# A graph network on one core: gathers without bounds and clearing, and typed messages selected in PE's banks

### Which function is being tuned?

```
h = max(layernorm(x), 0);  x = x + segment_sum(h[src] * w, dst)
h = max(layernorm(x), 0);  x = x + four rounds of { a = segment_sum((h @ W[t].T + b[t])[src], dst); h = GRU(a, h) }   # t: one of 4 edge types
h = max(layernorm(x), 0);  x = x + segment_sum(concat(h[src] @ Wn[node type], attr) @ Wm[edge type], dst)             # 2 node, 3 edge types
h = max(layernorm(x), 0);  x = x + (softmax attention of h over the edges of each destination) + bias
```

### What was edited?

In `gather_rows` the indirect DMAs lose their bound (the register and `oob_is_err=False`), and POOL no longer waits for `s_init`. The memsets of the ring `g` go in `graph_round`, `typed_round` and `logits_round`; in the typed round the memset of `attr` stays and raises `s_init`, for which only SP waits now. In the typed round type 0's messages are summed in one of two banks `p_m` (by chunk parity), DVE selects types 1 and 2 into that bank and scans from it; the tile `msg`, ACT's copy into it and the semaphore of that copy go. The second bank `p_c` goes, so the centering of a chunk waits until ACT has copied the chunk before it. PE's `w_bot` waits for DVE's selections of the chunk before and for the scan of the chunk two before.

```diff
-def gather_rows(nc, pool, table, idx, g, s_init, s_read, s_g, count=ROWS):
-    limit = pool.to_reg(count - 1)
-    pool.wait_ge(s_init, 1)
+def gather_rows(nc, pool, table, idx, g, s_read, s_g):
...
-                in_offset=bass.IndirectOffsetOnAxis(ap=idx[:, 8 * c + j:8 * c + j + 1], axis=0),
-                bounds_check=limit, oob_is_err=False).then_inc(s_g[c % RING], 16)
+                in_offset=bass.IndirectOffsetOnAxis(ap=idx[:, 8 * c + j:8 * c + j + 1], axis=0)).then_inc(s_g[c % RING], 16)
...
-            nc.vector.memset(g[:], 0.0).then_inc(s_init, 1)
...
-        msg = sb("msg", [P, 2, L])
...
-        p_w = [ps(f"p_w{k}") for k in range(3)]
-        p_c = [ps(f"p_c{h}") for h in range(2)]
+        p_m = [ps(f"p_m{h}") for h in range(2)]
+        p_w = [ps(f"p_w{k}") for k in (1, 2)]
+        p_c = ps("p_c")
...
                     for k in range(3):
-                        pe.matmul(p_w[k][:], lhsT=m.w_top[:, k, :], rhs=xo[:, h], start=False, stop=True).then_inc(s_w, 1)
+                        to = p_m[h] if k == 0 else p_w[k - 1]
+                        pe.matmul(to[:], lhsT=m.w_top[:, k, :], rhs=xo[:, h], start=False, stop=True).then_inc(s_w, 1)
...
-                    if not is_below(j - 3, 2):
-                        pe.wait_ge(s_h3, j - 4)
+                    if not is_below(j - 3, 1):
+                        pe.wait_ge(s_h3, j - 3)
...
                     if not is_below(c, 1):
-                        pe.wait_ge(s_m0, c)
                         pe.wait_ge(s_sel, 2 * c)
+                    if not is_below(c, 2):
+                        pe.wait_ge(s_scan, 4 * (c - 1))
...
-                    nc.scalar.copy(msg[:, h], p_w[0][:]).then_inc(s_m0, 1)
...
-            nc.vector.memset(attr[:], 0.0)
-            nc.vector.memset(g[:], 0.0).then_inc(s_init, 1)
+            nc.vector.memset(attr[:], 0.0).then_inc(s_init, 1)
...
-                    dve.wait_ge(s_m0, c + 1)
...
-                        nc.vector.copy_predicated(msg[:, h], mask[:, h, 3 + k], p_w[k][:]).then_inc(s_sel, 1)
+                        nc.vector.copy_predicated(p_m[h][:], mask[:, h, 3 + k], p_w[k - 1][:]).then_inc(s_sel, 1)
```

More of the change, by code:

```diff
@@ L1215, in graph_round @@
             x1T = sb("x1T", [P, 2, L])
-        s_init = sem("init")
         s_tick = sem("tick")
@@ L1273, in _ @@
         def _(pool):
-            gather_rows(nc, pool, m.tab[step], m.lab_i, g, s_init, [(s_t, 1)], s_g)
+            gather_rows(nc, pool, m.tab[step], m.lab_i, g, [(s_t, 1)], s_g)
         @block.tensor
@@ L1477, in typed_round @@
         s_w = sem("transformed")
-        s_m0 = sem("message_begun")
         s_sel = sem("selected")
@@ L1533, in _ @@
         def _(pool):
-            gather_rows(nc, pool, m.h2, m.lab_i, g, s_init, [(s_gs, 1)], s_g)
+            gather_rows(nc, pool, m.h2, m.lab_i, g, [(s_gs, 1)], s_g)
         @block.tensor
@@ L1568, in body @@
                     pe.wait_ge(s_x3, j - 2)
-                    if not is_below(j - 3, 2):
-                        pe.wait_ge(s_h3, j - 4)
+                    if not is_below(j - 3, 1):
+                        pe.wait_ge(s_h3, j - 3)
                     for k in range(4):
-                        mm = pe.matmul(p_c[1 - h][:, k * P:(k + 1) * P], lhsT=x3T[:, 1 - h, k * P:(k + 1) * P], rhs=m.center[:], start=True, stop=True)
+                        mm = pe.matmul(p_c[:, k * P:(k + 1) * P], lhsT=x3T[:, 1 - h, k * P:(k + 1) * P], rhs=m.center[:], start=True, stop=True)
                     mm.then_inc(s_c, 1)
@@ L1576, in body @@
                     if not is_below(c, 1):
-                        pe.wait_ge(s_m0, c)
                         pe.wait_ge(s_sel, 2 * c)
+                    if not is_below(c, 2):
+                        pe.wait_ge(s_scan, 4 * (c - 1))
                     for k in range(3):
-                        pe.matmul(p_w[k][:], lhsT=m.w_bot[:, k, :], rhs=aT[:, o], start=True, stop=False)
+                        to = p_m[o] if k == 0 else p_w[k - 1]
+                        pe.matmul(to[:], lhsT=m.w_bot[:, k, :], rhs=aT[:, o], start=True, stop=False)
             staged(pe, C, 3, body)
@@ L1623, in body @@
                         act.wait_ge(s_h3s[1 - h], landed(j - 5, 1 - h, 1))
-                    nc.scalar.copy(h3[:, 1 - h].rearrange("p j d -> p (j d)"), p_c[1 - h][:]).then_inc(s_h3, 1)
+                    nc.scalar.copy(h3[:, 1 - h].rearrange("p j d -> p (j d)"), p_c[:]).then_inc(s_h3, 1)
             staged(act, C, 3, body)
@@ L1660, in body @@
                     dve.wait_ge(s_sel, 2 * c + 2)
-                    scan_chunk(nc, dve, Chain(dve, s_scan, 4 * c), c, mask[:, h, 0], msg[:, h], tot[:, h], carry)
+                    scan_chunk(nc, dve, Chain(dve, s_scan, 4 * c), c, mask[:, h, 0], p_m[h], tot[:, h], carry)
                     dve.wait_ge(s_xl[h], landed(c, h, 1))
@@ L1721, in _ @@
         def _(pool):
-            gather_rows(nc, pool, m.h3, m.lab_i, g, s_init, [(s_hs, 1)], s_g)
+            gather_rows(nc, pool, m.h3, m.lab_i, g, [(s_hs, 1)], s_g)
         @block.tensor
```

### What does the profiler show before the change?

One profiled execution on the slowest core, in us unless ns is written; L12 is line 12 of the kernel. 1 busy time (PEld: TensorE's weight loads), 2 busy tenths in 40 slices (PEclk: granted clock), 3 DMA queues, 4 the chain that ended last, 5 costly groups with the idle time before them and its releaser, 6 DMA issues. The chain is left out here.

```text
span 6253.4 us, 69919 instructions
## 1 busy us (share of the span) xinstructions
PE 4126.8 (66%) x13088; PEld 2025.5 (32%) x13088; DVE 4263.6 (68%) x6225; ACT 2817.3 (45%) x4941; POOL 4215.3 (67%) x3977
## 2 busy tenths in 40 slices
PE   0019888987777759997997899799968860102221
PEld 0004444444434334443443444344434430001110
DVE  3868888988888857776776777677746554546431
ACT  0346666677776745554554555444433321110000
POOL 2877777753434467776775777677667767774777
PEclk9999999999999979998998999999989985555555
DMA  2986555455454544443443444354445542223331
GB/s 69 297 273 208 197 171 180 157 159 164 150 165 148 160 131 123 120 123 94 123 121 100 119 120 124 105 140 135 137 107 145 148 119 71 75 71 88 103 98 55
DMA packets 701774, 843.23 MB, mean 135 GB/s; under 512 B 183377, under 2 KB 339524, under 8 KB 701646
## 3 DMA queue, kind: packets, MB, share of 16 engines
q1 hardware_dynamic: 554684, 715.49, 35.2%
q0 software_dynamic: 129360, 125.36, 10.0%
q10 hardware_dynamic: 17602, 1.05, 0.2%
HBM read 420.11 MB, written 425.30 MB: 135 GB/s over the span
## 5 line engine op out<-in xcount | busy, mean ns | idle before, releaser
L385 POOL DMA_INDIRECT step_g<-f_rows,lab_i x1568 | 1649.1, 1052 | 604.5 <-issue 476.5
L773 POOL DMA_INDIRECT nd_g<-h_and_label,src_i x392 | 429.9, 1097 | 553.9 <-ACT sgn_t L1007 445.3
L1428 DVE COPY_PREDICATED step_p_m<-step_mask,step_wb 128x512 f32<-128x512 uint8 x588 | 411.9, 701 | 330.7 <-ACT step_wb L1373 300.3
L1334 PE MATMUL step_p_w<-step_gT,wT 128*128 128x512 f32 x1176 | 609.5, 600 | 6.2 <-ACT step_wb L1373 6.2
L749 POOL DMA_INDIRECT nd_xg<-in_x,dst_i x392 | 449.2, 1146 | 235.9 <-issue 119.1
L1982 POOL DMA_INDIRECT out<-attend_o,last_i x392 | 406.4, 1037 | 177.7 <-issue 119.1
L385 POOL DMA_INDIRECT typed_g<-h_rows,lab_i x392 | 405.8, 1035 | 172.1 <-issue 119.1
L764 POOL DMA_INDIRECT h_and_label<-slot,lab_at x392 | 430.9, 1099 | 128.8 <-issue 126.0
L385 POOL DMA_INDIRECT logits_g<-h_rows,lab_i x392 | 412.7, 1053 | 153.0 <-issue 119.1
L1373 ACT ACTIVATE step_wb<-step_p_w,bias 128x512 f32<-128x512 f32 x588 | 400.5, 681 | 131.6 <-PE step_p_w L1334 131.3
L1083 DVE SCALAR_TENSOR_TENSOR nd_pre<-nd_p_n,bias,nd_rg 128x512 f32<-128x512 f32 x392 | 293.4, 748 | 176.1 <-ACT nd_rg L950 150.7
(11 more groups left out here) (275 smaller groups left out, 9941.2 us busy)
## 6 DMA issues: line engine op xcount, KB each, us to landing
f_rows<-nd_ro SPq DMA_DIRECT2D x294, 256.0 KB, 3.9
h_rows<-nd_cen SPq DMA_DIRECT2D x98, 512.0 KB, 3.8
step_mask<-masks SPq DMA_DIRECT2D x392, 128.0 KB
step_fT<-f_turned SPq DMA_DIRECT2D x196, 256.0 KB
f_turned<-step_fn SPq DMA_DIRECT2D x147, 256.0 KB, 2.1
f_rows<-step_rows SPq DMA_DIRECT2D x147, 256.0 KB
h_and_label<-nd_hx SPq DMA_DIRECT2D x49, 528.0 KB
f_rows<-nd_h SPq DMA_DIRECT2D x49, 512.0 KB, 3.0
```

The costliest lines, as they stand in the source:

```text
L385: nc.gpsimd.indirect_dma_start(out=g[:, c % RING, j, :], out_offset=None, in_=table, in_offset=bass.IndirectOffsetOnAxis(ap=idx[:, 8 * c + ...
L773: nc.gpsimd.indirect_dma_start(out=g[:, c % 2, j, :], out_offset=None, in_=m.ht, in_offset=bass.IndirectOffsetOnAxis(ap=m.src_i[:, 8 * c + ...
L1334: pe.matmul(p_w[:], lhsT=m.wT[:, WK + k, :], rhs=gT[:, h], start=True, stop=True).then_inc(s_w, 1)
L1428: nc.vector.copy_predicated(p_m[h][:], mask[:, h, k], wb[:, k - 1]).then_inc(s_sel, 1)
```

### How fast was the old version?

| | us |
|---|---|
| three runs | 6267.4, 6253.86, 6259.91 (median 6259.91) |
| profiled execution, its own time | 6255.21 |
| its span | 6253.4 |
| POOL busy | 4215.3 (67% of the span) |
| DVE busy | 4263.6 (68%) |
| PE busy | 4126.8 (66%) |
| ACT busy | 2817.3 (45%) |

### What was predicted before the run?

POOL's back-to-back gathers were taken to bound the typed and logits rounds, with compute about equal in step 1 and bounding step 3. Only earlier round starts counted, -13.1 us from the 6259.9 median: 6246, own range 6238 to 6254, full range 6110 to 6268.

### Faster or slower?

New time over old: 0.986, so faster.

The changed kernel takes 6176.02 us (median of 4 runs, 6172.1 to 6182.1) against 6263.65 for the kernel before beside it: ratio 0.986, 95% interval 0.985 to 0.988. The profiled span is 6173.5 us against 6253.4, 79.9 less. Rival A happened, at half its price.

A forecast was written before the change was run, and what follows sets the result against it.

The forecast's parts named there:

- Rival A: Gathers by label, all rounds: without the bound each is 0.105 us shorter, 125 us in all, giving 6135; chance 0.30.
- The ring's memset and wait: Start of all six rounds: POOL's first gather comes sooner, 5 x 2.04 + 2.90 = 13.1 us saved.
- The gather without a bound: All 2352 gathers by label: dropping the bound was taken to change nothing, 0 us.
- the ends of -0.42 and +0.11 us: Limits per unchecked gather: 0.42 below from a plain DMA on POOL, 0.11 above from the slowest group of indirect DMAs.
- Steps under rival A: Steps 0 to 2: up to 18 us each until compute takes over at 10.39 per chunk; half taken, 27 together.
- Type 0 in a bank, centered rows in one: Typed round: dropped ACT copy and PE's new waits change nothing, 0 us; for the bank, -1.5 us as the best.
- Rival C: Typed round: earlier selection moves DVE's scaling against gathers; bad side +19 us, giving 6266, chance 0.09; good side -15.

### Why was the prediction right and wrong, point by point?

The range holds the time only because it spans rival A; the forecast's own range, 6238 to 6254, does not, and its mechanism, an unchanged gather, is refuted. A had the mechanism but not the sizes. With 53 ns for its 105, typed and logits give 42 us, the steps gave some 10 beside the memset and the earlier starts are worth 12: 64 of the 88 measured. The rest is about the stretch that went in typed and logits, 8 and 19 us, which A's sum had left out. No line of the prediction gives 6176: that it lies inside the range is owed to the range's width.

- **The ring's memset and wait**, -13.1 us: right. Alone it gave 14; the rows of the two starts give 1.87 and 2.42 us, with the first for steps too 5 x 1.87 + 2.42 = 11.8.
- **The gather without a bound**, "so I take no change: 0 us": the step that failed. It measured -53 ns a gather and 57 us alone. I held the identical instruction with its bound to be the nearest row, but that row says nothing of what the bound costs; between the ends of -0.42 and +0.11 us, with POOL uncovered, zero was no estimate. The lower end was misread besides: the 580 ns are of a plain DMA that writes a whole chunk of 256 KB, 2 KB from each of 128 partitions, not 128 rows of 256 bytes. Rival A named mechanism, rounds and signs, with 105 ns for 53.
- **Steps under rival A**: up to 18 us each, half of it taken, 27 together; they gave 15.4, of which some 6 are the memset's. The bound by compute was read rightly from PE's lag and at 10.39 too low: that was one of 48 spacings that ran from 10.29 to 11.27 us while POOL set them, no floor of the chain; now that compute sets them they are 10.73 on the mean.
- **Type 0 in a bank, centered rows in one**, 0 us: the tail held. From typed's last gather to SP's first transfer of logits it took 31.3 us before and 31.7 now; that POOL's own wait fell from 33.9 to 32.4 is the memset of logits, not the tail. In the changed kernel's steady round PE waited neither for ACT's copy of centered rows nor for the scan. But the claim missed that the gathers of the whole round would change: 9 us alone.
- **Rival C**, stretch in typed from the earlier selection: on its good side, 8 us (mean less median 38 to 18 ns). The new selection added no stretch, as expected: none of the 53 gathers that started beside it took longer. In logits, where I had expected none, the phase moved as well and gave 19.

### What carries over to other kernels?

Leave the bound off an indirect DMA whose indices are known to be in range; before counting the gain, look how far the consumer's last turn stands behind the last gather, since a growing lag swallows it. An operation whose price no row shows needs a run of its own, not the row of its neighbour. Beside back-to-back indirect DMAs keep one input of each DVE instruction in a PE bank, or a shift of half a microsecond can decide over nearly 20 us a round, as it did in logits.

### What did the runs show that was not expected?

Stretch follows a simple law in these traces: a gather that starts while DVE runs a scaling, product or selection with two buffer inputs takes longer by what is left of that instruction, less 0.13 us (48 gathers of logits before: 0.122 to 0.131; 226 beside the changed kernel's step selections: 0.117 to 0.140), beside a scan less 0.19 (68 scatters of the changed kernel's last round: 0.185 to 0.191). Who starts first matters: beside the second scaling of logits before, the 5 gathers that started in its first 0.024 us were not stretched, the 43 that started from 0.033 us on were. Beside scans that read a bank, none of 95 scatters was stretched. The rows show it: 5195.53 + 1.51 before has 0.63 us of scaling left, less 0.13 is 0.50, and took 0.51 longer.
